# First two attention stages of a decoder kernel: parts of the next group stand at other places among the pairs

**Trace summary.** One profiled execution on the slowest core, in us unless ns is written; L12 is line 12 of the kernel. 1 busy time (PEld: TensorE's weight loads), 2 busy tenths in 40 slices (PEclk: granted clock), 3 DMA queues, 4 the chain that ended last, 5 costly groups with the idle time before them and its releaser, 6 DMA issues.

```text
span 3147.6 us, 49455 instructions
## 1 busy us (share of the span) xinstructions
PE 2695.4 (86%) x16576; PEld 1841.3 (58%) x16576; DVE 1900.7 (60%) x3513; ACT 1524.2 (48%) x2641; POOL 1498.4 (48%) x1619
## 2 busy tenths in 40 slices
PE   5888888876888888878999999899888888868996
PEld 2333333323555566645688887697455555557885
DVE  3788888784787678863222222501688988883211
ACT  4565666543776666631122221444666666643332
POOL 3577666673545567634322222200345555543443
PEclk8999999988999999989999999899999999978998
DMA  9700000001005000002377775200000100006875
GB/s 326 240 0 1 0 1 1 1 0 38 20 16 189 1 1 0 1 22 89 104 217 207 210 211 156 71 1 1 1 16 31 37 33 31 22 20 193 231 216 155
DMA packets 137956, 244.75 MB, mean 78 GB/s; under 512 B 15936, under 2 KB 111424, under 8 KB 127040
## 3 DMA queue, kind: packets, MB, share of 16 engines
q1 hardware_dynamic: 111168, 207.61, 20.1%
q0 software_dynamic: 26592, 34.63, 5.6%
HBM read 151.28 MB, written 92.73 MB: 78 GB/s over the span
## 4 chain that ended last, share of the span: by engine, by line
PE 34%; DVE 6%; issue 6%; POOL 6%; ACT 2%; DMA 2%; POOLq 0%; DVEq 0%; ACTq 0%
PE PS L2442 11%; PE PS L2398 6%; PE PS L2066 4%; PE PS L2705 3%; PE PS L2718 3%; POOL e_hs L1544 3%; DMA out<-e_dead,f_token 2%; POOL e_qs L1547 1%; DVE e_mx L1447 1%; PE PS L1399 1%; POOL rows_in_place L878 1%; PE PS L2057 1%; DVE e_pr L1451 1%; PE PS L1337 1%; DVE e_den L1458 1%
## 5 line engine op out<-in xcount | busy, mean ns | idle before, releaser
L578 POOL TENSOR_TENSOR u_in<-dtx,b_rep 128x512 f32<-128x512 f32 x256 | 325.1, 1293 | 201.3 <-ACT b_rep L559 200.1
L594 DVE TENSOR_TENSOR_SCAN state<-PS,u_in 128x512 f32<-128x512 f32 x256 | 312.2, 1220 | 59.2 <-POOL u_in L578 34.9
L551 PE MATMUL PS<-scaled,ident 128*128 128x512 f32 x512 | 295.6, 661 | 28.8 <-DVE scaled L588 28.7
L2459 ACT ACTIVATE d_act_b<-PS 128x256 f32<-128x256 f32 (+2 forms) x192 | 76.6, 400 | 447.5 <-PE PS L2442 409.8
L1544 POOL TENSOR_TENSOR e_hs<-e_pr 128x512 f32<-128x512 f32 x128 | 162.9, 1272 | 236.5 <-ACT e_pr L1511 235.1
L1544 POOL TENSOR_TENSOR u_hs<-u_pr 128x512 f32<-128x512 f32 x128 | 166.1, 1298 | 229.1 <-ACT u_pr L1511 228.5
L2442 PE MATMUL PS<-d_unit_T,d_w 128*128 128x256 f32 (+1 forms) x1280 | 260.7, 356 | 1.1 <-ACT d_unit_T L2452 1.1
L2468 DVE TENSOR_TENSOR d_hid<-d_act_b,PS 128x256 f32<-128x256 f32 (+2 forms) x192 | 84.4, 440 | 283.3 <-ACT d_act_b L2459 246.1
L2362 POOL DMA_INDIRECT out_by_token<-d_y_rows,d_token x71 | 110.8, 1561 | 300.3 <-DVE d_y_rows L2489 201.6
L567 ACT ACTIVATE PS<-dt,decay_rate 128x508 f32<-128x508 f32 x256 | 173.5, 687 | 138.0 <-DVE state L594 136.1
L2442 PEld LDWEIGHTS PS<-d_unit_T,d_w 128*128 128x128 f32 x1280 | 221.0, 190 | 26.3 <-DVE d_hid L2468 1.3
(11 more groups left out here) (453 smaller groups left out, 6145.1 us busy)
## 6 DMA issues: line engine op xcount, KB each, us to landing
d_w<-in_d_w SPq DMA_DIRECT2D x42, 1024.0 KB, 6.1
e_dead<-in_f_w SPq DMA_DIRECT2D x40, 1024.0 KB
rows_in_place<-blank SPq DMA_DIRECT2D x136, 272.0 KB, 4.7
d_w<-in_d_w SPq DMA_DIRECT2D x42, 512.0 KB
rows_by_expert<-zeros SPq DMA_DIRECT2D x36, 272.0 KB, 3.6
d_unit_rows<-rows_by_expert SPq DMA_DIRECT2D x31, 272.0 KB
e_dead<-rows_in_place SPq DMA_DIRECT2D x31, 272.0 KB
X<-in_x SPq DMA_DIRECT2D x8, 512.0 KB, 11.7
```

Source lines behind the costliest of these rows:

```text
L551: nc.tensor.matmul(YB[:, c], ident[:], scaled[:, (KD * n + c) % RC], start=False, stop=n == NS - 1).then_inc(m_y, 1)
L578: nc.gpsimd.tensor_tensor(u_in[:, k % RU], dtx[:, p, c], b_rep[:, n % RB], ALU.mult).then_inc(m_u, 1)
L594: nc.vector.tensor_tensor_scan(state[:, k % 2], DECAY[:, k % RD], u_in[:, k % RU], 0.0, ALU.mult, ALU.add).then_inc(m_h, 1)
```

**Old kernel.**

| what | before |
|---|---|
| median of 3 runs | 3156.68 us |
| the profiled execution's own time, its span | 3149.4 us, 3147.6 us |
| mean granted TensorE clock | 0.949 |
| busy over the span: PE, PEld, DVE, ACT, POOL | 86%, 58%, 60%, 48%, 48% |
| first `u_mx` of stage b to last `u_mx` of stage c | 765.7 us to 1355.4 us |
| 850 to 900 us (stage b): PE, DVE, ACT, POOL busy | 43.25, 39.05, 34.75, 25.18 us of 50 |
| 1050 to 1100 us (b to c): PE, DVE, ACT, POOL busy | 41.81, 34.72, 32.48, 30.47 us of 50 |
| 1200 to 1250 us (stage c): PE, DVE, ACT, POOL busy | 45.38, 40.73, 34.81, 38.71 us of 50 |

**Reference program.**

```python
def _L0_xattn_ref(q, k, v, Wq, Wk, Wv):          # stage b: q from x, k and v from ctx_1024
    qp, kp, vp = relu(q @ Wq.T), relu(k @ Wk.T), relu(v @ Wv.T)
    E = NORM * einsum('bqhd,bkhd->bhqk', heads(qp), heads(kp))   # 16 heads of 16
    return einsum('bhqk,bkhd->bqhd', softmax(E), heads(vp))

def _L0_ffn_ref(X, ...):                         # its first half is stage c
    h = rmsnorm(X, norm1_w)
    q, k, v = h @ wq, h @ wk, h @ wv
    attn = softmax(q k^T * scale)
    X = X + (attn v) @ wo
    ...                                          # experts: the next stage

x = x + _L0_attn_ref(_layernorm(x), ...)         # a state space layer, before b
x = x + _L0_xattn_ref(_layernorm(x), ctx_1024, ctx_1024, ...)    # b
x = x + _L0_ffn_ref(_layernorm(x), ...)                          # c, then experts
...
```

**Patch.** Only `PLAN` changes. The instructions are the same, and the positions of stage e's statistics and fronts, `ROUTE` and `LAST` keep their values or fall at the same yields.

```diff
     PLAN = {
-        "b": dict(front=[2, 5, 8, 12, 15, 18, 28, 32], taken=[2, 4, 8, 14, 2, 18, 28, 38],
-                  back=[22, 25], out_at=[22, 24], early=[14, 14, 24]),
-        "c": dict(front=[0, 5, 8, 12, 18, 20, 22, 30], taken=[2, 4, 8, 14, 18, 4, 24, 28],
-                  back=[25, 32], out_at=[26, 36], early=[6, 18, 24]),
-        "begin_c": dict(setup=4, early=[[6, 18, 24], [6, 18, 24]], front=[5, 8, 12, 15, 18, 22, 28, 32], taken=[6, 8, 14, 16, 18, 22, 28, 34],
-                        back=[0, 2], out_at=[2, 4], last_back=[0, 0], last_out=[0, 2]),
-        "e": dict(... taken=[2, 14, 6, 18, ...] ...),
+        "b": dict(front=[2, 4, 6, 12, 16, 20, 27, 32], taken=[1, 3, 8, 14, 16, 18, 28, 38], back=[22, 25],
+                  out_at=[22, 24], early=[16, 15, 24]),
+        "c": dict(front=[2, 3, 8, 11, 17, 20, 22, 29], taken=[0, 3, 8, 13, 18, 18, 23, 28], back=[24, 32],
+                  out_at=[26, 35], early=[6, 19, 24]),
+        "begin_c": dict(setup=17, early=[[8, 16, 24], [12, 18, 38]], front=[7, 7, 12, 14, 17, 22, 22, 32],
+                        taken=[5, 7, 14, 14, 18, 20, 28, 29], back=[1, 1], out_at=[2, 4], last_back=[2, 2],
+                        last_out=[0, 1]),
+        "e": dict(... taken=[2, 14, 14, 18, ...] ...),
```

More of the change, by code:

```diff
@@ L989, in decoder_kernel @@
-        "e": dict(front=[2, 12, 18, 18, 22, 42, 48, 52, 55, 60, 62, 70], taken=[2, 14, 6, 18, 22, 42, 46, 52, 54, 58, 64, 74],
-                  back=[0, 8], out_at=[2, 8], early=[16, 30, 48]),
-    }
[L992 to L999, removed]
+        "b": dict(front=[2, 4, 6, 12, 16, 20, 27, 32], taken=[1, 3, 8, 14, 16, 18, 28, 38], back=[22, 25],
+                  out_at=[22, 24], early=[16, 15, 24]),
@@ new lines, in decoder_kernel @@
+        "c": dict(front=[2, 3, 8, 11, 17, 20, 22, 29], taken=[0, 3, 8, 13, 18, 18, 23, 28], back=[24, 32],
[3 more added lines that the diff above has]
+                        last_out=[0, 1]),
+        "e": dict(front=[2, 12, 18, 18, 22, 42, 48, 52, 55, 60, 62, 70],
+                  taken=[2, 14, 14, 18, 22, 42, 46, 52, 54, 58, 64, 74], back=[0, 8], out_at=[2, 8],
+                  early=[16, 30, 48]),
+    }
@@ new lines, in decoder_kernel @@
+    ROUTE = dict(stats=14, scale=8, norm=18, turn=[25, 32, 32], taken=[26, 28], add=36, exp=34,
+                 route=[36, 46, 46, 48], rank=50, scatter=[50, 50, 54, 58, 58, 64, 68, 68])
+    LAST = dict(back=[52, 0], out_at=[54, 2], total=54, early_table=58, late_total=58, late_table=62,
+                route=dict(stats=4, scale=5, norm=16, turn=[24, 28, 34], taken=[26, 30], add=36, exp=40,
+                           route=[42, 44, 46, 52], rank=52, scatter=[56, 60, 64, 68, 72, 76, 80, 84]))
```

**After the run.** The kernel needs nearly the same time, 0.44% less.

The kernel after takes 3138.24 us (median of 13 runs, 3129.12 to 3160.47) against 3156.68 us before (13 runs on the same chips, 3145.44 to 3164.05). The ratio is 0.9956 with a 95% interval of 0.9942 to 0.9971, so 0.3 to 0.6% faster. The profiled execution has a span of 3131.8 us against 3147.6.

A forecast was written before the change was run, and what follows sets the result against it. The prediction took a loop between VectorE and TensorE to bound stages b and c. Its terms, 6 + 2 + 2 + 2 = 12 us, taken from 3156.7 us gave about 3145 us, with a range of 3130 to 3160 us.

The forecast's parts named there:

- The sign: Whole kernel: faster by over 0.2% at chance 0.64, within 0.2% at 0.25, slower by over 0.2% at 0.11.
- the bound: Stages b and c: a loop between VectorE and TensorE, with VectorE waiting 87.6 us for scores in 45 places.
- Stage b, 6 us: Stage b: statistics fall behind the softening and one product, not two, precedes the scores; 1 us per turn over 6 turns.
- Last turn of b, 2 us: Last turn of b: k0 evicted ahead of the draw shortens q1's wait and VectorE's 5.33 us for scores; about 2 us.
- First turn of c, 2 us: First turn of c: odd unit's transposes ahead of back parts and tr0 start ScalarE some 4 us earlier; 2 us counted.
- Stage c, 2 us: Stage c: tr0 moves behind the transposes, where TensorE waits for ScalarE's copy; 0.3 to 0.5 us in 6 further turns.
- The rival: Stage b: k1 ahead of transposes delays ScalarE 1.9 us in 7 turns, last turn 2 us more; 3172 us, slower chance 0.11.

**Why the prediction was right in sum and not in its terms.**

Main cause. (A turn is the work on one group of 4 sequences, counted from its first maxima to those of the next; turns 0 to 7 are stage b, 8 to 15 stage c.) In stage b the next scores on TensorE had to wait for two things: TensorE's own queue with two projection products ahead of the scores (q1 and k1, 1.9 us each), and, 1.6 us earlier, VectorE's softening, which statistics of 1.9 us delayed. The change puts k1 behind the scores, q1 behind the spreads and transposes, and the statistics behind the softening. The scores then start 2.73 us earlier after the values, and k1 behind them costs 1.45 us, which leaves 1.28 us a turn. With the statistics left where they were the first number is only 1.53 us and the balance 0.08; with the products left it is nothing, since the scores still stand behind k1; with q1 left it is 1.72 us and the balance 0.26. With stage b's row alone the kernel took 0.9971 of the time before (0.9955 to 0.9987), and its first seven turns 239.1 us instead of 248.7, which is 9.6 of the 15.75 us that the traces show (turn 0 ran at a mean clock of 0.95 instead of 0.90, and some 0.6 us of the 9.6 are owed to that). In a turn with statistics each part alone is worth almost nothing: turn 4 took 35.67 us before and 35.69 with the statistics moved alone, 35.58 with q1 and k1 alone, 35.39 with the statistics and k1, and 34.39 with all of it. In turn 6, which has no statistics of b, q1 and k1 alone brought 1.17 us (33.88 against 35.05). The rest, 6.1 us, came in the three turns at the handover between the stages.

- **Predicted 3145 us, 12 us less, faster.** Measured 3138.24 us; by the ratio of the two kernels (0.9956) 14 us less. The sign held, and in stage b so did the bound: the loop of scores and softening set the time, and the wait for scores in both stages shrank by 20 us. That the sum came so close is partly luck: a term that was too small made up for two that the runs do not bear out.
- **Stage b, 6 us (1 us a turn in 6 turns).** The mechanism held, in the form that the statistics fall into a wait and the scores no longer stand behind two products. The term was too small: 1.3 us a turn and 2.0 us in turn 0, which was not counted, make 9.7 us (some 0.6 of them the clock's). What the prediction did not see is that in a turn with statistics no part works without the others. The cost that it named for k1 behind the scores was there: the way from the scores to the next odd maxima grew from 6.86 to 8.31 us in turns 1 to 5, and the way from the values to the scores shrank by 2.73 us, from 6.90 to 4.17.
- **Last turn of b, 2 us, from k0's eviction ahead of the draw.** Held: with that eviction put back (and the last back, which stands in the next turn) the turn took 42.09 us instead of 39.93 at the same clock, and the wait for the scores rose from 1.86 to 4.04 us. The whole turn came out 2.7 us shorter.
- **First turn of c, 2 us, from the transposes ahead of the last back.** The turn was 1.4 us shorter, but the step that failed is that transposes ahead of the back would bring the rest forward. The values still stand behind the back and tr0, which waits for VectorE's second addition to `X`: they started 5.63 us after the maxima ahead of the back, and 5.83 us with both parts of the back put ahead of the transposes again. With them put back, and the clock at its full level, this turn took 36.20 us instead of 39.13 at a mean clock of 0.91. The idle time of 8.61 us on ScalarE, on which the step rested, lay in a turn with a granted clock of 0.92 and had tr0 ahead of the transposes as well; what each of these gave stays open.
- **Stage c, 2 us from moving tr0 behind the transposes.** Failed: turns 10 to 14 took 185.59 and 185.61 us. In turn 11 ScalarE's copy did start 0.34 us earlier in the turn (9.05 instead of 9.39 us) and so did the values, but VectorE, with its own work and no wait for either, began its next softening at the same place (10.95 and 10.96 us), and the scores behind it did not move. The 1.93 us gained in turn 9 came with the clock: across the eight traces that turn took 38.61 to 38.63 us at a granted clock of 1.00, 40.18 to 40.81 at 0.92 and 42.11 at 0.88, whichever order it had.
- **The rival (k1 behind the scores costs 1.9 us a turn, 3172 us).** It did not come; its cost was real (1.45 us a turn) but smaller than the 2.73 us gained ahead of it.

What the clock gave, as against the order, in the three turns of the handover: with the old order they took 125.3 us in the kernel before, and 123.1 us with stage b's row alone; with the new order 119.2 us in the kernel after, and 118.8 us with everything but that row. The parts of them at half clock add up to some 20, 10, 14 and 10 us, worked out from length and granted clock. At 10 us each the order is worth 4.3 us (123.1 less 118.8), but these two kernels also differ in stage b's row. With the same row in both, and 0.35 us for each us at half clock (turn 9 took 3.5 us more with 10.1 us at half clock), the order is worth 2.9 us with the old row and 5.1 us with the new. So, as an estimate, 3 to 5 of the 6.1 us are the order and 1 to 3 the clock. Which move beside k0's eviction gives the rest of the order's share stays open.

The Trainium skill (PSUM — Partial Sum Buffer, section Engine vs sequencer instructions) says that ScalarE, VectorE and GpSimd take their queues strictly first in, first out, and that matmuls start and complete in program order. The traces agree: in the kernel with only the statistics moved, the scores had everything they needed at 976.45 us and still started at 979.81, behind k1.

**What to carry to other kernels.**

When two engines hand a loop back and forth, ask for each handover which input comes last and how far behind it the next one is. Here the second came 1.6 us behind the first, and moving a product out of the way costs 1.45 us elsewhere, so one part alone looked worthless and all together gave 1.3 us a turn; an experiment with one part alone would have dismissed each. And count a gain by turns of the loop in the trace, not by totals: parts of this kernel with identical instructions scattered by about 10 us between traces.

**What the runs showed of the hardware that was not expected.**

- The granted clock of TensorE falls to the lower of its two levels (1.2 instead of 2.4 GHz) for short stretches in the first turn of b and in the three turns at the handover of the two stages (turns 7 to 9), and which turn is hit differs between kernels whose instructions in that turn are the same. In turn 9 a granted clock of 0.88 cost 3.5 us (42.11 against 38.61), one of 0.92 cost 1.6 to 2.2 us.
- The Trainium skill (TensorE: Matmul & The Clock Gate, section What's actually happening) says of a kernel's start that the number of matmuls before the clock rises varies from run to run of one kernel. Something like it shows in the middle of this kernel, in turn 9, which had the same order in the kernel before (0.88) and in that with stage b's row alone (1.00); no run here repeated one kernel's profile, so that it varies for one and the same kernel isn't shown.
- VectorE's pair of copies of the reciprocals (`u_rec`), the same two instructions each time, took about 0.36 us at most places and 0.9 to 2.1 us at a few; in the last turn of b it took 0.36 us in the kernel before and 1.44 us with stage b's row alone, and that turn was 1.2 us longer at the same mean clock. What held it is not shown.
- The first maxima of stage b came between 765.7 and 777.4 us in the eight traces though everything ahead of them is the same in all kernels, and the stretch from the last turn of c to the end took 1813.6 to 1822.3 us. Together that is more than the 15.75 us by which the traces before and after differ.
